# Four fillers in SBUF that move the start addresses of weights, streams and large buffers

## The chip, the cores and the metric

One core of a Trainium2 chip runs the whole program in one launch. The metric is the device time of one execution in microseconds (us). The three timed runs of the kernel before took 1480.95, 1481.67 and 1477.17 us; their median is 1480.95 us.

## The reference

The input is `x` of 64 graphs x 128 nodes x 256 features and one 128 x 128 adjacency. Four blocks follow one another, each with a layer norm, a ReLU and a residual:

```python
h = jnp.maximum(_layernorm(x, axis=-1), 0.0)
x = x + _L0_gnn_ref(h, W, a, beta, adj)            # graph attention: h @ W, masked scores, softmax, att @ h, ELU
h = jnp.maximum(_layernorm(x, axis=-1), 0.0)
x = x + _L1_gnn_ref(h, adj, weight, bias)          # (adj @ h) @ weight + bias
h = jnp.maximum(_layernorm(x, axis=-1), 0.0)
x = x + _L2_gnn_ref(h, adj, adj, w3, u3, w4, w5, u5, biases)   # gated update, 3 steps:
#   a = adj @ h;  z = sigmoid(w3 [a,a] + u3 h);  r = sigmoid(w4 [a,a] + u3 h)
#   hv = tanh(w5 [a,a] + u5 (r*h));  h = (1-z)*h + z*hv
h = jnp.maximum(_layernorm(x, axis=-1), 0.0)
x = x + _L3_gnn_ref(h, adj, Wq, bq, Wk, bk, Wv, bv, Wo, bo)    # 8-head masked attention
```

All data is float32.

## The kernel before

`x` stays in SBUF for the whole program (`x_stream`, 64 KB in each partition). The work goes in 16 groups of four graphs (512 tokens), and in four stages, one function each: `layer0`, `layer1`, `layer2`, `layer3`. Loops over groups are rolled; each engine has its program written out by hand, and semaphores alone hold the engines together.

**Two kinds of matmul.** In `layer0`, and wherever a tile is transposed or gathered over the adjacency (lines 292, 315, 332, 774, 969, 999, 1315), TensorE works on plain `F32` tiles. Where a weight is applied in the later stages, both operands are split into a high and a low part, which are declared `F32R`, and three products hi x hi, hi x lo and lo x hi are summed in PSUM. The profile prints both types as f32; the F32R matmuls are those of these lines:

- L785 `project` of `layer1`: the transposed tokens `yT` are stationary, `W1` moves, 256 columns.
- L959 `passes` of `layer2`: a 128 x 128 piece of `u3`, `w3`, `w4`, `w5` or `u5` is stationary, and the stream `hT_s`, `aT` or `rh_s` moves, 512 columns. A turn issues 60 of them (24 into `pR`, 12 into `pZ`, 24 into `pH`), there are 6 turns to a pair of groups and 8 pairs, so 48 turns.
- L860 `project_feature` (queries and keys: `wq`, `wk` stationary, the token stream moves, 512 columns), L869 `project_values` (the token stream stationary, `wv` moves, 256 columns) and L1378 `project_outputs` (`oT` stationary, `wo` moves, 256 columns) of `layer3`; the first group of L860 and L869 is issued at the end of `layer2`.

In `layer2`, VectorE and ScalarE turn the products into the next state between the turns of two interleaved groups; in `layer3` GpSimd subtracts the row maxima (L1529) and adds the output bias to `x` (L1541).

**Where a tile lies in SBUF.** `sb(...)` reserves SBUF in the order of the calls, and gives each tile a whole number of 32-byte pieces of every partition. Tiles made in a `with` block are given back at its end, so that `layer1`, `layer2` and `layer3` reuse the space of `layer0`. The tables that all stages share and the weights come first, in `build`:

```python
c.rstd, c.nmr = sb("rstd", [128, B]), sb("nmr", [128, B])
c.W0 = sb("W0", [128, C, D])
c.wa = sb("wa", [128, 2, C])
c.bias1, c.bias3 = sb("bias1", [128, D]), sb("bias3", [128, D])
c.W1 = pair("W1", [128, C, D])
```

`wa` takes 16 bytes of a partition and so a piece of 32; everything behind it begins 32 bytes behind a multiple of 64. Six biases of 8 bytes each stand between the weights and the first stream buffer `v`. Within `layer0` the tables `top`, `total` and `rtotal` stand ahead of `u`, `low`, `ex` and the raw weights, and within `layer3` three tables of the same names ahead of `probT`, `wide`, `spread`, `o` and `oT`. Inside a tile, every slice that is used as an operand of the F32R matmuls begins at a multiple of 512 bytes from the tile's start.

Of the kernel before, what the change touches and what calls it, by code (L numbers as in the profile page):

```python
# [216 lines left out]
def layer0(nc, t, c, gth):  # L217
# [5 lines left out]
    with ExitStack() as ctx:  # L223
        sb = lambda n, s, d=F32: ctx.enter_context(nc.sbuf_tensor("l0_" + n, s, d))
# [8 lines left out]

        rows_a, rows_b = sb("rows_a", [2, TOK]), sb("rows_b", [2, TOK])
        top, total, rtotal = sb("top", [128, GB]), sb("total", [128, GB]), sb("rtotal", [128, GB])
        u, low, ex = sb("u", [128, GB, D]), sb("low", [128, GB, D]), sb("ex", [128, GB, D])
        w_raw = {k: sb(f"raw_{k}", [128, C, 2 * D]) for k in ('w3', 'w4', 'w5')}
        u_raw = {k: sb(f"raw_{k}", [128, C, D]) for k in ('u3', 'u5')}
# [1010 lines left out]
def layer3(nc, c, att, out):  # L1249
# [8 lines left out]
    with ExitStack() as ctx:  # L1258
        sb = lambda n, s, d=F32: ctx.enter_context(nc.sbuf_tensor("l3_" + n, s, d))
# [4 lines left out]
        logit = sb("logit", [128, HR, M, N])  # L1264
        prob = [sb(f"prob{e}", [128, HR, M, N]) for e in range(2)]
        top, total, rtotal = (sb(n, [128, HR, M]) for n in ("top", "total", "rtotal"))
        probT = sb("probT", [128, HR, M * N])
        wide, spread, o = sb("wide", [128, M, HR, HD]), sb("spread", [128, M * N]), sb("o", [128, M * N])
        oT = [sb(n, [128, C, UB * N], F32R) for n in ("oT_hi", "oT_lo")]
# [372 lines left out]
def build(nc, t, out):  # L1642
    c = Chip()
    with ExitStack() as ctx:
        c.x = ctx.enter_context(nc.sbuf_tensor("x_stream", [128, B, D], F32))
        sb = lambda n, s, d=F32: ctx.enter_context(nc.sbuf_tensor(n, s, d))
        pair = lambda n, s: (sb(n + "_hi", s, F32R), sb(n + "_lo", s, F32R))
        c.ident, c.adj, c.adjT, c.mask = (sb(n, [128, N]) for n in ("ident", "adj", "adjT", "mask"))
        c.beta = sb("beta", [128, 1])
        c.eps, c.power, c.minus = (sb(n, [128, GB]) for n in ("eps", "power", "minus"))  # L1650
        c.x_landed = [ctx.enter_context(nc.semaphore(f"x_landed{g}")) for g in range(G)]
        c.rstd, c.nmr = sb("rstd", [128, B]), sb("nmr", [128, B])
        c.W0 = sb("W0", [128, C, D])
        c.wa = sb("wa", [128, 2, C])
        c.bias1, c.bias3 = sb("bias1", [128, D]), sb("bias3", [128, D])
        c.W1 = pair("W1", [128, C, D])
        c.w3, c.w4, c.w5, c.u3, c.u5 = (pair(n, [128, C, D]) for n in ("w3T", "w4T", "w5T", "u3T", "u5T"))
        c.wq, c.wk, c.wv, c.wo = (pair(n, [128, C, D]) for n in ("wq", "wk", "wv", "wo"))
        c.bz, c.br, c.bh, c.bq, c.bk, c.bv = (sb(n, [128, C]) for n in ("bz", "br", "bh", "bq", "bk", "bv"))
        c.v = sb("v", [128, GB, D])  # L1660
        c.settled_dve, c.settled_pool = (ctx.enter_context(nc.semaphore(n)) for n in ("settled_dve", "settled_pool"))
        prepare(nc, t, c)
        with ExitStack() as gated_start:
            with ExitStack() as banks:
                gth = Gather(nc, ctx, banks)
                layer0(nc, t, c, gth)
                att = Attention(nc, ctx)
                gat = Gated(nc, gated_start)
                layer1(nc, c, gth, gat)
            layer2(nc, c, gat, att)  # L1670
        layer3(nc, c, att, out)
# [14 lines left out]
```

## Time and profile before

| what | value |
|---|---|
| median of three runs | 1480.95 us (1477.17 to 1481.67) |
| the profiled execution, its own time | 1480.1 us |
| its span in the trace | 1478.2 us |
| TensorE (PE) busy | 1411.6 us, 95% |
| VectorE (DVE) / ScalarE (ACT) / GpSimd (POOL) busy | 1074.1 / 974.3 / 467.5 us |
| granted clock of TensorE, mean | 0.985 |

How to read it: the span is the time from the first to the last instruction, the time of the run has some 2 us around it. PE is busy while a matmul runs, and PEld while weights are loaded, beside it. Matmuls are pipelined: one takes some 0.39 us from its start to its end, but the next starts before that end, so what a matmul costs in a dense stretch is the distance from start to start and not its own length. The granted clock is given as a share: 1.00 is the 2.4 GHz level and 0.50 the 1.2 GHz level.

### The profile page before, as it was taken

What the parts mean: (1) busy time and instruction counts of PE and PEld (TensorE: products, weight loads), DVE (VectorE), ACT (ScalarE), POOL (GpSimd) and SP (SyncE); (2) the same over time, 40 slices, a digit from 0 to 9 for tenths busy, and PEclk for the clock granted to TensorE, in tenths of its full rate; (3) what the DMA queues carried; (4) which work ended last, traced back from release to release, by engine and by line L of the source; (5) the groups of instructions that cost most, each with busy time, mean ns of one, the idle gap of its engine ahead of it and who ended that gap; (6) DMA issues with size and microseconds to landing.
All of it is one profiled execution on the core that took longest, in us unless ns stands there. A gap on an engine that the chain in (4) does not pass through costs nothing. (4 is left out here: it accounts for less than half of the span.)

```text
span 1478.2 us, 27802 instructions
## 1 busy us (share of the span) xinstructions
PE 1411.6 (95%) x9561; PEld 1181.5 (80%) x9561; DVE 1074.1 (73%) x2017; ACT 974.3 (66%) x1826; POOL 467.5 (32%) x494
## 2 busy tenths in 40 slices
PE   4999969899999999999999999999997999999997
PEld 2666669888888888888888888888886888888886
DVE  3899989856665765756766657657566988888896
ACT  4888866555655555656556555556556888888885
POOL 2689968700000100100100001001004556566564
PEclk9999979999999999999999999999998999999999
DMA  9100000000000000000000000000000000000001
GB/s 291 53 0 0 0 1 1 1 1 1 0 1 0 0 0 0 0 0 0 0 0 0 0 0 0 0 0 1 1 1 1 30 21 21 28 21 28 22 22 37
DMA packets 23086, 21.63 MB, mean 15 GB/s; under 512 B 3328, under 2 KB 22144, under 8 KB 23040
## 3 DMA queue, kind: packets, MB, share of 16 engines
q1 hardware_dynamic: 23040, 21.05, 4.4%
q8 instruction: 25, 0.41, 0.1%
q14 instruction: 21, 0.17, 0.0%
HBM read 12.66 MB, written 8.39 MB: 14 GB/s over the span
## 5 line engine op out<-in xcount | busy, mean ns | idle before, releaser
L197 POOL TENSOR_TENSOR l_ve<-l_mv,eps 128x4 f32<-128x4 f32 x32 | 6.4, 200 | 788.0 <-DVE l_mv L189 787.9
L1177 DVE TENSOR_TENSOR l_aT_lo<-l_pT,l_aT_hi 128x512 fp32r<-128x512 f32 x94 | 63.6, 690 | 131.0 <-ACT l_aT_hi L1092 131.0
L1529 POOL TENSOR_TENSOR l_logit<-l_logit,l_top 128x512 f32<-128x512 f32 x128 | 131.8, 1041 | 62.1 <-DVE l_top L1573 56.4
L1568 DVE TENSOR_TENSOR l_logit<-l_pS,mask 128x512 f32<-128x512 f32 x128 | 84.7, 683 | 42.2 <-PE l_pS L1353 42.2
L1185 DVE TENSOR_TENSOR l_d<-l_hv,l_hT 128x1024 f32<-128x1024 f32 x48 | 58.9, 1226 | 77.2 <-ACT l_hv L1100 76.4
L1100 ACT ACTIVATE l_hv<-l_pH,bh 128x512 f32<-128x512 f32 x96 | 66.0, 688 | 71.2 <-PE l_pH L959 71.2
L1106 ACT ACTIVATE l_hT_hi<-l_hT 128x512 fp32r<-128x512 f32 x64 | 39.5, 633 | 103.1 <-DVE l_hT L1193 103.1
L1474 ACT ACTIVATE l_prob<-l_logit 128x512 f32<-128x512 f32 x128 | 80.6, 630 | 33.7 <-POOL l_logit L1529 31.2
L1092 ACT ACTIVATE l_aT_hi<-l_pT 128x512 fp32r<-128x512 f32 x94 | 54.2, 592 | 68.0 <-PE l_pT L999 68.0
L999 PEld LDWEIGHTS l_pT<-adjT,l_nat 128*128 128x128 f32 x752 | 90.4, 191 | 5.1
L999 PE MATMUL l_pT<-adjT,l_nat 128*128 128x128 f32 x752 | 91.5, 275 | 0.0
L1468 ACT ACTIVATE l_probT<-l_pT 128x512 f32<-128x512 f32 x128 | 69.5, 600 | 27.0 <-PE l_pT L1367 27.0
L1126 ACT ACTIVATE l_r<-l_pR,br 128x512 f32<-128x512 f32 x96 | 62.0, 680 | 37.4 <-PE l_pR L959 35.2
L1573 DVE TENSOR_REDUCE l_top<-l_logit 128x4 f32<-128x512 f32 x128 | 83.8, 675 | 0.0
L1214 DVE TENSOR_TENSOR l_rh<-l_r,l_hT 128x512 f32<-128x512 f32 x96 | 63.1, 685 | 25.4 <-ACT l_r L1126 25.4
L1589 DVE TENSOR_REDUCE l_total<-l_prob 128x4 f32<-128x512 f32 x128 | 79.9, 676 | 0.3 <-ACT l_prob L1474 0.3
L1220 DVE TENSOR_TENSOR l_rh_lo<-l_rh,l_rh_hi 128x512 fp32r<-128x512 f32 x96 | 61.9, 687 | 24.8 <-ACT l_rh_hi L1132 24.8
L959 PE MATMUL l_pR<-l_hT_hi,u3T_hi 128*128 128x512 f32 x192 | 76.3, 397 | 3.7 <-PEq L702 3.7
L959 PE MATMUL l_pH<-l_rh_hi,u5T_hi 128*128 128x512 f32 x192 | 79.7, 415 | 0.0
L959 PE MATMUL l_pH<-l_aT_hi,w5T_hi 128*128 128x512 f32 x192 | 79.6, 415 | 0.0
L1137 ACT ACTIVATE l_z<-l_z,bz 128x512 f32<-128x512 f32 x96 | 64.0, 719 | 22.1 <-DVE l_z L1227 22.1
L1367 PE MATMUL l_pT<-ident,l_prob 128*128 128x128 f32 x512 | 69.8, 280 | 8.2 <-ACT l_prob L1474 5.1
(259 smaller groups left out, 4559.4 us busy)
## 6 DMA issues: line engine op xcount, KB each, us to landing
x_stream<-in_x SPq DMA_DIRECT2D x16, 512.0 KB, 8.7
out<-x_stream SPq DMA_DIRECT2D x32, 256.0 KB, 2.1
l_raw_w<-in_L_gnn_w_w SPq DMA_DIRECT2D x3, 512.0 KB, 8.0
l_raw_u<-in_L_gnn_u_w SPq DMA_DIRECT2D x2, 256.0 KB, 8.6
a_bc<-in_L_gnn_a SPq DMA_DIRECT2D x1, 256.0 KB, 5.0
W<-in_L_gnn_W SPq DMA_DIRECT2D x1, 256.0 KB, 5.4
l_L_gnn_Wq<-in_L_gnn_Wq SPq DMA_DIRECT2D x1, 256.0 KB, 7.9
l_L_gnn_Wk<-in_L_gnn_Wk SPq DMA_DIRECT2D x1, 256.0 KB, 7.4
```

Of the source, the lines that this page charges most:

```text
L959: ins = pe.matmul(out[:], weight[wi][:, k, co * 128:co * 128 + 128], moving[mi][:, k, :], start=first and n == 0, stop=last and n == len(t ...
L999: last = pe.matmul(pT[k][:, b * N:b * N + N], nat[:, b, k * 128:k * 128 + 128], c.adjT[:], start=True, stop=True)
L1100: act.activation(hv[:, co, :], pH[co][:], ACT.Tanh, bias=c.bh[:, co:co + 1]).then_inc(hv_tanh, 1)
L1137: act.activation(z[:, co, :], z[:, co, :], ACT.Sigmoid, bias=c.bz[:, co:co + 1]).then_inc(z_sig, 1)
L1177: dve.tensor_tensor(aT[1][:, k, :], pT[k][:], aT[0][:, k, :].bitcast(F32), ALU.subtract).then_inc(a_lo_ready, 1)
L1367: last = pe.transpose(pT[r % 2][:, m * N:m * N + N], prob[p][:, r, m, :], c.ident[:])
L1468: act.activation(probT[:, r, :], pT[r % 2][:], ACT.Copy).then_inc(probT_ready, 1)
L1474: act.activation(flat(prob[p][:, r]), flat(logit[:, r]), ACT.Exp).then_inc(prob_ready, 1)
L1529: pool.tensor_tensor(logit[:, r], logit[:, r], bcast(top[:, r], N), ALU.subtract).then_inc(shifted, 1)
L1568: dve.tensor_tensor(logit[:, r], pS[r][:].rearrange("p (m n) -> p m n", n=N), bcast_mid(c.mask[:], M), ALU.add).then_inc(masked, 1)
L1573: dve.tensor_reduce(top[:, r], logit[:, r], AX.X, ALU.max).then_inc(top_ready, 1)
L1589: dve.tensor_reduce(total[:, r], prob[p][:, r], AX.X, ALU.add).then_inc(total_ready, 1)
```

## The change

Four tiles are reserved that nothing reads or writes. They move the start of what is reserved behind them; no instruction is added, removed or moved to another place on any engine.

```diff
@@ layer0
         top, total, rtotal = sb("top", [128, GB]), sb("total", [128, GB]), sb("rtotal", [128, GB])
+        sb("lead_rows", [128, 40])
         u, low, ex = sb("u", [128, GB, D]), sb("low", [128, GB, D]), sb("ex", [128, GB, D])
@@ layer3
         top, total, rtotal = (sb(n, [128, HR, M]) for n in ("top", "total", "rtotal"))
+        sb("lead_rows", [128, 16])
         probT = sb("probT", [128, HR, M * N])
@@ build
         c.wa = sb("wa", [128, 2, C])
+        sb("lead_weights", [128, 56])
         c.bias1, c.bias3 = sb("bias1", [128, D]), sb("bias3", [128, D])
...
         c.bz, c.br, c.bh, c.bq, c.bk, c.bv = (sb(n, [128, C]) for n in ("bz", "br", "bh", "bq", "bk", "bv"))
+        sb("lead_streams", [128, 32])
         c.v = sb("v", [128, GB, D])
```

Start addresses within a partition, as the built programs have them, in bytes behind a multiple of 256 (in brackets: behind a multiple of 64):

| tiles | before | after |
|---|---|---|
| `x_stream`, `ident`, `adj`, `adjT`, `mask` | 128 (0) | 128 (0) |
| `W0` | 0 (0) | 0 (0) |
| `bias1`, `bias3`, `W1`, `w3`, `w4`, `w5`, `u3`, `u5`, `wq`, `wk`, `wv`, `wo` (hi and lo) | 32 (32) | 0 (0) |
| `v`, `h`, `hT`, `hw`, `bhw`, `leak`, `e`, `prob`, `probT` of `layer0` | 224 (32) | 64 (0) |
| `u`, `low`, `ex` and the raw `w3`, `w4`, `w5` of `layer0` | 64 (0) | 64 (0) |
| `yT` of `layer1`; all buffers of `layer2` (`nat`, `hT`, `hT_s`, `aT`, `r`, `z`, `rh`, `rh_s`, ...) | 224 (32) | 64 (0) |
| `qT`, `kT`, `xn`, `hT`, `logit`, `prob` of `layer3` | 224 (32) | 64 (0) |
| `probT`, `wide`, `spread`, `o`, `oT` of `layer3` | 160 (32) | 64 (0) |

## Rows read from the trace of the kernel before

**Rows 1.** The page: span, and busy time of each engine.
```profile
span 1478.2 us, 27802 instructions
PE 1411.6 (95%) x9561; PEld 1181.5 (80%) x9561; DVE 1074.1 (73%) x2017; ACT 974.3 (66%) x1826; POOL 467.5 (32%) x494
```

**Rows 2.** Busy time by stretch: layer 0, 1, 2, 3; mean clock is PEclk.
```profile
core 0: us, PE busy (x) PEld busy (x) DVE busy (x) ACT busy (x) POOL busy (x), PEclk, DMA share, GB/s
0.00:210.00 210.00, 173.40 (x809) 122.49 (x809) 173.93 (x432) 156.96 (x360) 151.15 (x172) 0.95 0.19 61
210.00:290.00 80.00, 76.49 (x648) 76.33 (x648) 69.27 (x196) 51.44 (x98) 63.47 (x82) 0.98 0.00 1
292.00:1105.00 813.00, 812.97 (x4137) 675.37 (x4138) 522.94 (x863) 472.84 (x828) 40.58 (x60) 1.00 0.00 0
1105.00:1478.00 373.00, 348.75 (x3969) 307.31 (x3967) 306.46 (x525) 292.77 (x540) 211.47 (x180) 0.98 0.07 23
```

**Rows 3.** The same stretch of layer 2, instructions of L959 alone.
```profile
292.00:1105.00 813.00, 700.97 (x2880) 531.72 (x2880) 1.00 0.00 0
```

**Rows 4.** PE in order of time, layer 2: start us, length us, instruction.
```profile
700.12 0.39 PE L959 MATMUL l_pR<-l_hT_hi,u3T_lo 128*128 128x512 f32 x1
700.35 0.39 PE L959 MATMUL l_pR<-l_hT_hi,u3T_hi 128*128 128x512 f32 x1
...
704.79 0.39 PE L959 MATMUL l_pR<-l_aT_lo,w4T_hi 128*128 128x512 f32 x1
705.02 0.40 PE L959 MATMUL l_pR<-l_aT_hi,w4T_lo 128*128 128x512 f32 x1
705.26 1.04 PE L969 MATMUL l_pT<-ident,l_hT 128*128 128x128 f32 x8
```

**Rows 5.** PE in order of time, layer 1.
```profile
243.17 0.28 PE L785 MATMUL l_pZ<-W_hi,l_yT_lo 128*128 128x256 f32 x1
...
245.64 0.28 PE L785 MATMUL l_pZ<-W_hi,l_yT_lo 128*128 128x256 f32 x1
```

**Rows 6.** PE in order of time, layer 0: one row stands for eight matmuls.
```profile
105.37 1.89 PE L332 MATMUL l_pO<-l_hw,l_probT 128*128 128x256 f32 x8
```

**Rows 7.** Groups by line: busy us, mean ns of one.
```profile
L332 PE MATMUL l_pO<-l_hw,l_probT 128*128 128x256 f32 x128 | 31.0, 385 | 2.3 <-ACT l_probT L432 2.3
L969 PE MATMUL l_pT<-ident,l_hT 128*128 128x128 f32 x384 | 49.7, 272 | 0.0
```

**Rows 8.** The last matmuls: PE in order of time, and their stretch's busy times and clock.
```profile
1472.63 0.41 PE L1378 MATMUL l_pW<-wo_hi,l_oT_hi 128*128 128x256 f32 x1
...
1474.34 0.41 PE L1378 MATMUL l_pW<-wo_lo,l_oT_hi 128*128 128x256 f32 x1
1472.80:1474.60 1.80, 1.80 (x10) 1.65 (x8) 0.00 (x0) 0.00 (x0) 0.00 (x0) 0.50 0.00 0
```

**Rows 9.** PE in order of time, layer 3: output and value projections.
```profile
1208.41 0.28 PE L1378 MATMUL l_pW<-wo_hi,l_oT_lo 128*128 128x256 f32 x1
...
1209.59 0.28 PE L1378 MATMUL l_pW<-wo_lo,l_oT_hi 128*128 128x256 f32 x1
...
1211.54 0.28 PE L869 MATMUL l_pS<-wv_lo,l_hT_hi 128*128 128x256 f32 x1
...
1214.02 0.28 PE L869 MATMUL l_pS<-wv_lo,l_hT_hi 128*128 128x256 f32 x1
...
1218.56 0.29 PE L1378 MATMUL l_pW<-wo_hi,l_oT_lo 128*128 128x256 f32 x1
...
1219.76 0.28 PE L1378 MATMUL l_pW<-wo_lo,l_oT_hi 128*128 128x256 f32 x1
```

**Rows 10.** Weight loads behind the L1378 matmul that starts at 1209.59.
```profile
1209.47 0.19 PEld L1378 LDWEIGHTS l_pW<-wo_lo,l_oT_hi 128*128 128x128 f32 x1
1209.80 0.26 PEld L1393 LDWEIGHTS l_pO<-l_probT,v 128*32 128x32 f32 x11
```

**Rows 11.** Waits of PE within 1160:1440: total us, times, longest.
```profile
PE l_pS L1353 <- DVE l_hT_lo L1562: 4.9, 13, 0.5
```

**Rows 12.** VectorE groups by line: busy us, mean ns of one.
```profile
L1193 DVE TENSOR_TENSOR l_hT<-l_hT,l_d 128x512 f32<-128x512 f32 x96 | 61.6, 682 | 0.0
L1227 DVE TENSOR_TENSOR l_z<-l_pZ,l_rsum 128x512 f32<-128x512 f32 x96 | 61.4, 681 | 0.0
L1205 DVE TENSOR_TENSOR x_stream<-l_pT,x_stream 128x512 f32 (+1 forms) x32 | 20.5, 682 | 1.6 <-PE l_pT L969 1.6
```

## The prediction

> **What bounds the kernel now.** I read the page first: TensorE is busy 95% of the span, every other engine 73% or less [rows 1]. The busy times by stage come next. In layer 2, more than half of the span, TensorE is busy 812.97 of 813.00 us at the 2.4 GHz level (clock 1.00), while VectorE is busy 523 us and ScalarE 473 us [rows 2]. Nothing is waited for there that lasts, so a nanosecond per matmul is paid, or given back, in full. 2880 matmuls of one line, L959, hold 701 of those 813 us [rows 3]. Layer 1 is nearly as dense (76.5 of 80 us) and layer 3 less so (349 of 373 us); in layer 0 TensorE is busy 173 of 210 us, and VectorE as long [rows 2].
>
> So the third view is that of single matmuls in order of time, and the reader is to look at the distance between starts. From 700.12 to 705.02 us there are 21 steps: 4.90/21 = 0.2333 us for 512 columns [rows 4]. In layer 1, 21 steps from 243.17 to 245.64 make 0.1176 us for 256 columns [rows 5]. The difference is 0.1157 us for 256 columns, or 0.452 ns a column, and some 2 ns a matmul remain.
>
> Is that the engine's pace? Two other rows say that it is not. At the end of the program the clock falls to 0.50, and there the same L1378 matmuls of 256 columns start 1.71/8 = 0.2138 us apart [rows 8]: 0.835 ns a column at 1.2 GHz, which is 0.418 at 2.4 GHz. And plain F32 matmuls, at full clock, need two such steps a column: eight of 256 columns take 1.89 us with 0.385 for one, so (1.89 - 0.385)/7 = 0.215 us apart, and eight of 128 columns 1.04 us with 0.272 for one, so 0.110 us apart [rows 4, 6, 7]. That is 0.105 us for 256 steps, 0.41 ns a step, plus 2 to 4 ns a matmul. A 512-step matmul could thus be started every 0.216 us and a 256-step one every 0.109 us. The F32R matmuls lose **17.3 ns** in 512 columns and **8.6 ns** in 256. The loss grows with the columns, and vanishes at half clock; it looks like a moving operand that cannot be delivered fast enough at 4 bytes a step, and one step in thirteen is lost.
>
> It is not the load of the next weights: the L1378 matmul that starts at 1209.59 has the next load only at 1209.80, and takes the same 0.28 us as its neighbours, which have one under them [rows 9, 10].
>
> **The change, part by part.** No instruction is added, removed or moved. The fillers are never touched, so they cost no instruction and no transfer. What changes is where operands begin: all F32R operands, stationary and moving, begin 32 bytes behind a multiple of 64 before, and at a multiple of 64 after.
>
> *F32R matmuls.* No row of before shows one with a moving operand at a multiple of 64, so its price is bounded by the nearest rows. The lower bound of the pace is what F32 shows, 0.216 and 0.109 us; the upper one is the present pace plus what the worst row adds: the matmul at 705.02, under which weights are loaded that begin at the same 224 behind 256 as the stream that moves, is followed 0.24 us later where the rule is 0.233, so some 6 ns [rows 4]. I take the lower bound. The reason is that the loss belongs to the delivery of the moving operand alone, and that F32, which draws half as much per time, does not show it at the same odd start: `hw` in L332 begins at 224, as the streams do [rows 6, 7]. A delivery that is exactly used up by aligned pieces and loses a step whenever a piece crosses a boundary of 64 would look like this; one that is too slow at any start would too, and that is the first rival. Then:
>
> - layer 2: 2880 x 17.3 ns = 49.8 us, in full, since TensorE idles 0.03 us there [rows 2, 3]. VectorE's 523 us would then lie beside 763, so nothing else becomes the bound.
> - layer 1: 384 of L785 x 8.6 ns = 3.3 us.
> - layer 3, and the first group at the end of layer 2: 384 of L860 x 17.3 = 6.6 us, 768 of L869 and L1378 x 8.6 = 6.6 us, together 13.2. Here VectorE is busy 306 of 373 us, and PE already waits 0.36 us for `hT_lo` in each round of four graphs [rows 2, 11]; the value projections just ahead of that wait get shorter by 24 x 8.6 = 0.2 us, and VectorE does not. I take 9 and keep 0 and 13.2 as ends.
>
> Sum: 49.8 + 3.3 + 9 = 62 us, against the profiled execution's own 1480.1 us: **1418 us**. That execution lies 0.9 us below the median of the runs, which is nothing here.
>
> *F32 matmuls and transposes.* Their starts move too, but `W0`, at a multiple of 256, and `hw`, at 224, are both moving operands of the F32 kind, and the second has the pace of 0.215 us that its steps allow [rows 6, 7]. Nothing is taken, and nothing is left to lose but 1 to 2 us in layer 0.
>
> *VectorE, ScalarE, GpSimd.* A sum with `x_stream`, which begins at a multiple of 64 already, takes 682 ns; the same with tiles at 224 takes 681 and 682 [rows 12]. The start does not matter there: zero, and in layer 2 TensorE would hide it.
>
> **The page that speaks against it.** The Trainium skill, "SBUF — State Buffer", section Specifications (TRN2), says that SBUF is read in lines of 16 bytes, and that two accesses to a line give the full rate. Both 32 and 0 are multiples of 16, and four columns share a line; by that rule the sum is zero and the time stays 1480 us. The rows agree so far as F32 goes, but show a loss in F32R streams that do begin on such a line.
>
> **The rivals.** *1. The F32R pace is its own at any start* (no change). For it: the same 0.452 ns a column appears with a moving operand at 224 (L959) and at 32 (L785), with stationary ones at 32, 224 and 160 [rows 4, 5, 9], and 0.452 is the only pace that this type ever shows at full clock. Against it: all of these lie 32 behind a multiple of 64, so this is one test and not three. The time is 1480 us, within 1476 and 1485.
>
> *2. Part of the loss goes.* If only one of two crossings is spared, or the loss of a step moves to one in 25, 20 to 80% of 62 us remain: 1430 to 1468 us.
>
> *3. Slower: loads of weights meet the moving stream.* Before, a weight at 32 and a stream at 224 are 192 apart; after, 64. In layer 3 the output projection, whose stationary operand lies 128 from the moving one, runs unsteadily: ten steps in 1.20 us in one turn and in 1.18 in another, while the values, 64 apart the other way, keep 2.48/21 = 0.118 [rows 9]. And the load from the same offset costs some 6 ns [rows 4]. If the new distance met in this way in every L959 and L860 matmul, 3264 x 6 ns = 20 us and 1152 x 3 ns = 3 us would be added: 1503 us; it is measurable from 1.4 ns a matmul on (4.4 us over 3264). Against it: the distances 64 and 192 merely change places between L959 and L785, and both run steadily now.
> The Trainium skill, "TensorE: Matmul & The Clock Gate", section "Step-by-step: what each phase is for", says that TensorE reads its moving operand and its weights through two ports of their own, so that a load takes nothing from the running matmul; by that this rival is worth nothing. The 0.24 us behind 705.02 does not quite agree [rows 4].
>
> *4. The change does not do what it says* is excluded: the built program has the addresses of the table.
>
> **How the numbers follow.** Full removal 0.42, with a range of its own of 1412 (all of layer 3, and a little elsewhere) to 1432 (nothing of layer 3, a tenth of layer 2 lost); a part 0.05; no change 0.38; slower 0.15. The likeliest gives the time, 1418 us. A measurement of this kernel can tell some 0.3%, 4.4 us, from no change. The range reaches from 1412 over the partial cases to 1486, which takes in the whole of rival 1; rival 3 beyond 1486 and the far ends are left out, about 0.18. Faster by over 0.3%: 0.42 + 0.05 = 0.47; within: 0.38; slower: 0.15.
>
> **What would show it.** Right: in layer 2, starts of L959 0.216 us apart and the stretch shorter by some 50 us with TensorE still without idle time; L785, L869 and L1378 0.109 apart; F32 rows and VectorE's 681 ns as they were. Rival 1: 0.233 and 0.118 unchanged to the nanosecond. Rival 3: starts over 0.235, or unsteady as in the output projection. The forecast is wrong at its root if the pace stays and the time moves nevertheless, since then the addresses act on an engine that I priced at zero.

## The result, and the profile after

| | before | after |
|---|---|---|
| median of seven runs each | 1480.95 us (1477.17 to 1481.67) | 1468.97 us (1460.52 to 1472.38) |
| ratio, 95% interval | | 0.9921 [0.9897, 0.9946] |
| span of the profiled execution | 1478.2 us | 1467.2 us |
| TensorE busy | 1411.6 us | 1396.2 us |

The kernel is 0.8% faster, more than the 0.3% that a measurement can tell, but by 12 us and not by 62. The page has the same 27802 instructions. Line numbers grow by one from `layer0` on and by two in `layer3`, so L959 is L960 now, L785 L786, L860 and L869 L861 and L870, L1378 L1380.

Busy times by stage of the changed kernel, as in [rows 2], and under them the same stretch of layer 2 for L960 alone, as in [rows 3]:

```profile
0.00:213.00 213.00, 172.95 (x809) 122.32 (x809) 173.73 (x433) 157.28 (x360) 152.18 (x174) 0.96 0.19 60
213.00:293.00 80.00, 77.75 (x648) 77.59 (x648) 68.97 (x195) 51.56 (x98) 62.44 (x80) 0.96 0.00 1
295.00:1096.00 801.00, 801.00 (x4137) 677.28 (x4138) 523.32 (x863) 476.82 (x828) 40.27 (x60) 1.00 0.00 0
1096.00:1467.00 371.00, 344.36 (x3969) 304.33 (x3967) 306.56 (x525) 292.07 (x540) 211.76 (x180) 0.98 0.07 23
...
295.00:1096.00 801.00, 688.54 (x2880) 533.67 (x2880) 1.00 0.00 0
```

The reader is to see three things. Layer 2 takes 801 us where it took 813, TensorE has no idle time there in either, and L960's 2880 matmuls are 700.97 - 688.54 = 12.4 us shorter. VectorE, ScalarE and GpSimd do the same work in the same time to within 1%. Between the first matmuls of the stages (for layer 1 the first L785), layers 0 to 3 took 214.1, 78.0, 812.9 and 373.3 us before and take 216.8, 78.1, 801.1 and 371.3 us now: 11.8 us come from layer 2, 2.0 from layer 3, none from layer 1, and layer 0 is 2.7 us longer in this execution (below).

Single matmuls in order of time, layer 2 of the changed kernel, against [rows 4]:

```profile
697.09 0.39 PE L960 MATMUL l_pR<-l_hT_hi,u3T_lo 128*128 128x512 f32 x1
697.32 0.39 PE L960 MATMUL l_pR<-l_hT_hi,u3T_hi 128*128 128x512 f32 x1
...
701.67 0.39 PE L960 MATMUL l_pR<-l_aT_lo,w4T_hi 128*128 128x512 f32 x1
701.90 0.39 PE L960 MATMUL l_pR<-l_aT_hi,w4T_lo 128*128 128x512 f32 x1
702.13 1.03 PE L970 MATMUL l_pT<-ident,l_hT 128*128 128x128 f32 x8
```

From 697.09 to 701.90 there are 21 steps: 4.81/21 = 0.2290 us for 512 columns. It was 0.2333, and 0.216 was forecast. The steps come in threes of 226, 229 and 232 ns, where before each was 233. The last one before L970, under which `hT` is loaded as weights, now from 64 behind a multiple of 256 as the stream that moves, takes 0.23 us and no longer 0.24.

The same view of layer 1 and layer 3, against [rows 5, 9]:

```profile
245.97 0.28 PE L786 MATMUL l_pZ<-W_hi,l_yT_lo 128*128 128x256 f32 x1
...
247.97 0.28 PE L786 MATMUL l_pZ<-W_lo,l_yT_hi 128*128 128x256 f32 x1
...
1201.46 0.28 PE L870 MATMUL l_pS<-wv_hi,l_hT_hi 128*128 128x256 f32 x1
...
1203.72 0.28 PE L870 MATMUL l_pS<-wv_lo,l_hT_hi 128*128 128x256 f32 x1
...
1208.48 0.28 PE L1380 MATMUL l_pW<-wo_lo,l_oT_hi 128*128 128x256 f32 x1
...
1209.54 0.28 PE L1380 MATMUL l_pW<-wo_lo,l_oT_hi 128*128 128x256 f32 x1
...
1220.31 0.28 PE L1380 MATMUL l_pW<-wo_hi,l_oT_lo 128*128 128x256 f32 x1
...
1221.10 0.28 PE L1380 MATMUL l_pW<-wo_lo,l_oT_hi 128*128 128x256 f32 x1
```

L786 keeps its pace (17 steps in 2.00 us, 0.1176 each). The value projections L870 go from 0.118 to 0.113 us (20 steps in 2.26 us), and the output projections L1380 show two paces: in the first turn shown nine steps take 1.06 us, 0.118 each (0.1184 before), in the next seven take 0.79 us, 0.113 each. Of 31 turns in this execution 11 settle at the quick pace; over all turns the mean goes from 118.4 to 116.6 ns. What the prediction priced at zero did not move:

```profile
L1194 DVE TENSOR_TENSOR l_hT<-l_hT,l_d 128x512 f32<-128x512 f32 x96 | 61.6, 682 | 0.0
L1228 DVE TENSOR_TENSOR l_z<-l_pZ,l_rsum 128x512 f32<-128x512 f32 x96 | 61.4, 681 | 0.0
L970 PE MATMUL l_pT<-ident,l_hT 128*128 128x128 f32 x384 | 49.6, 272 | 0.0
```

These three groups have the times of [rows 7, 12].

### The profile page after: what moved, and what is told of

It reads as the page before. It is cut to its first block and busy times, and to the rows that moved or that the text cites. A ratio compares the mean times of both kernels' runs of the same rounds, so it can differ in the third digit from the quotient of the medians.

```text
span 1467.2 us, 27802 instructions
## 1 busy us (share of the span) xinstructions
PE 1396.2 (95%) x9561; PEld 1181.7 (81%) x9561; DVE 1073.8 (73%) x2017; ACT 978.2 (67%) x1826; POOL 467.3 (32%) x494
## 5 line engine op out<-in xcount | busy, mean ns | idle before, releaser
L197 POOL TENSOR_TENSOR l_ve<-l_mv,eps 128x4 f32<-128x4 f32 x32 | 13.9, 435 | 777.5 <-DVE l_mv L189 777.5
L960 PE MATMUL l_pH<-l_rh_hi,u5T_hi 128*128 128x512 f32 x192 | 79.8, 416 | 0.0
L960 PE MATMUL l_pR<-l_hT_hi,u3T_hi 128*128 128x512 f32 x192 | 76.3, 397 | 3.7 <-PEq L703 3.7
L960 PE MATMUL l_pH<-l_aT_hi,w5T_hi 128*128 128x512 f32 x192 | 79.5, 414 | 0.0
```

The lines of the kernel that those rows point to most:

```text
L960: ins = pe.matmul(out[:], weight[wi][:, k, co * 128:co * 128 + 128], moving[mi][:, k, :], start=first and n == 0, stop=last and n == len(t ...
```

## The experiments

Five theories were put against one another; the expectations name them by letter. **A**: the load of the next weights meets the stream that moves, and the distance between the two starts decides. **B**: the start of the moving operand alone (the prediction's). **C**: the start of the weights alone. **D**: a matmul and its own weights. **E**: the 4-byte stream has a pace of its own, whatever the starts. Edits of the kernel are shown against the changed kernel. In what follows the *distance* is the start of the moving operand minus that of the stationary one, modulo 256 bytes. In L959 it was 224 - 32 = 192 and is now 64 - 0 = 64; in L785 and L869 it was 64 and is now 192.

Three kernels measure the pace by itself. They load `x`, copy pieces of it into F32R tiles, run series of 24 matmuls, and store `x`; all of the computation is left out. The paces quoted are means over the last 18 steps of a series, record by record.

### Pace by start, first look

```python
...
for w in (0, 32, 64, 128):                       # start of the weights
    out += [layer2(w, m) for m in range(0, 512, 32)]    # m: start of the stream; the order of L959
...
```

> This kernel leaves out the whole computation (it copies x to the output) and issues 156 series of 24 F32R matmuls whose moving operand and weights begin where a list says: the same two operands 24 times, or the order of hi and lo of the gated layer (512 columns), of the value projection and of layer 1 (256 columns). Theory A, the load of the next weights meets the moving stream: the pace of a series depends on both starts, and with weights of 32 columns in place of 128, so that a load is a quarter as long, 512 columns take 218 us/1000 or less at any start. Theory B, the start of the moving operand alone: 0.233 us per 512 columns wherever it begins 32 behind a multiple of 64, 0.229 or less at multiples of 64, the same for all starts of the weights and with weights of 32 columns as well. Theory C, the start of the weights alone: the same with the weights' start in place of the stream's. The series with the starts of the kernel before must give 0.2333 and that with those of the changed kernel a repeating 0.232, 0.226, 0.229, or the series is not the same thing.

In these series 512 columns took 226.7 to 227.8 ns at a distance of 0, 228.9 at 64, and 233.2 to 234.4 at 32, 96, 128, 160, 192 and 224. A stream at one and the same start ran at either pace, by where the weights were: with both at 32 it took 226.7, as with both at 0. So B and C fall, each as a rule about one operand. No series came to 216; those with weights of 32 columns, for which A had expected 218 or less, took 231.6 to 240.0. One did not fit: in the exact addresses of the changed kernel, a distance of 64, the pace was 233.3; the second look, with each series begun alike, gave 228.9 for these. Two rows of 256 columns, at distances of 192 and 64:

```profile
225.64 2.99 PE L87 MATMUL odd<-stream,weights 128*128 128x256 f32 x24
...
236.97 2.89 PE L87 MATMUL odd<-stream,weights 128*128 128x256 f32 x24
```

They ran at 117.8 and 113.3 ns. All seven series of 256 columns at 192 took 117.8; of seven at 64 this one took 113.3 and the others 117.8.

### Either part alone

Weights at multiples of 256, streams at 224 as before:

```diff
-        sb("lead_rows", [128, 40])
...
-        sb("lead_rows", [128, 16])
...
-        sb("lead_streams", [128, 32])
+        sb("lead_streams", [128, 8])
```

> Weights alone moved to multiples of 256; streams and large buffers stay at 224 (160 in the last stage). Theory A (pace set by the distance of both starts): a pace of L959 that is neither 0.2333 nor the 0.2287 of the change, anywhere between 0.216 and 0.24. Theory B (start of the moving operand): L959 stays at 0.2333, L869 with its moving weights falls from 0.1178 to 0.1136; time 1479 us. Theory C (start of the weights as stationary operand): L959 falls to 0.2287, L869 stays; time 1469 us.

Measured: 1481.69 us, ratio 1.0003 [0.9987, 1.0018]; layer 2 took 812.4 us. Streams at 64, weights at 32 as before:

```diff
-        sb("lead_weights", [128, 56])
...
-        sb("lead_streams", [128, 32])
+        sb("lead_streams", [128, 24])
```

> Streams and large buffers alone moved to 64 behind multiples of 256; weights stay at 32. Theory A: again a pace of its own. Theory B: L959 falls to 0.2287, L869 stays at 0.1178; time 1470 us. Theory C: L959 stays at 0.2333, L869 falls to 0.1136; time 1480 us.

Measured: 1479.6 us, ratio 0.999 [0.9978, 1.0002]; layer 2 took 813.2 us, although every stream began at a multiple of 64. L960 alone in layer 2 of this kernel:

```profile
291.50:1104.50 813.00, 700.96 (x2879) 533.67 (x2880) 1.00 0.00 0
```

That is the 700.97 us of [rows 3]. Neither part is worth anything by itself (the distances are 224 and 32); together they are worth 12 us. This is what a distance does, and no rule about one operand. L869 ran at 116.5 ns with the weights alone moved, where B had 113.6 and C 117.8, and at 118.3 with the streams alone moved.

### Both at one start, even and odd

Weights and streams at multiples of 256:

```diff
-        sb("lead_streams", [128, 32])
+        sb("lead_streams", [128, 16])
```

> As the change, but the streams and large buffers begin at multiples of 256 too, so that both operands have the same start. Theory A: slower than the change, by up to 6 ns a matmul in L959 (0.2287 to 0.235; time 1469 to 1488 us). Theories B and C: as the change, 0.2287 and 1469 us.

Measured: 1467.08 us, ratio 0.9912 [0.9891, 0.9933]; layer 2 took 796.4 us, with 226.7 ns for 512 columns, where A had expected the same start to be the slower one. Then both 32 bytes behind a multiple of 64, where every operand lay before the change:

```diff
-        sb("lead_weights", [128, 56])
...
-        sb("lead_streams", [128, 32])
+        sb("lead_streams", [128, 16])
```

> The kernel before with streams and large buffers moved so that they begin 32 behind multiples of 256, as the weights do: the distance is 0, and nothing begins at a multiple of 64. Theory A (distance): L959 0.2267 and the gated layer 796 us as in the run with both at multiples of 256, time 1467 us. Theory B or any theory by which a start at a multiple of 64 is needed: 0.2333, 813 us, time 1481 us.

Measured: 1462.18 us, ratio 0.9878 [0.9849, 0.9907]; layer 2 took 797.4 us. L960 alone in layer 2 of this kernel:

```profile
291.00:1088.00 797.00, 684.31 (x2878) 534.29 (x2879) 1.00 0.00 0
```

The 512-column matmuls begin nowhere at a multiple of 64, and L960 takes 684 us, less than the change's 688.5. The start that the prediction asked for is not needed at all.

### Pace by distance, second look

The same kind of kernel, with each series behind eight plain F32 matmuls so that all begin alike, in steps of 8 bytes; then 256 columns, and bf16:

```python
...
out += [layer2(0, m) for m in range(0, 256, 8)]
...
out += [layer3(w, 256) for w in range(0, 256, 16)]     # 256 columns, the order of L869
...
out += [[(512, 128, 65536 + d, 65536)] * 24 for d in (0, 64, 128, 192)]      # bf16
```

> Again no part of the computation: 93 series of 24 matmuls, each behind eight plain F32 matmuls, as the layers have them. Distance means the start of the moving operand less that of the weights, modulo 256 bytes. Theory A (the load of the next weights meets the moving stream): distances in steps of 8 bytes give 0.2267 at 0, 0.2287 at 64 and 0.2333 at 192 as in the first list of series, and a smooth or stepped course between; two operand pairs in turn, each 0 from its own weights and 128 from the next ones, give 0.2335, and each 128 from its own and 0 from the next 0.2267. Theory D (the matmul's own weights matter): the other way round, 0.2267 and 0.2335. Theory E (the floor above 0.216 is the delivery of 4 bytes a column): bf16 operands of 512 columns give 0.216 at every distance, and weights of 32, 64, 96 and 128 columns give F32R the same pace. If the load of weights alone made the floor, 32 columns would give 0.220 or less, which the first list (0.2316 at distance 0) speaks against already. The 256-column series: 0.1166 to 0.1202 by distance, and 0.1133 where the series falls into the quick pattern that the changed kernel shows in L869.

One row stands for one series of 24; the order of time is that of the program. Distances 0 and 8, then 64 and 72, then 192, then 256 columns at 0, 64 and 192, and bf16 at 0 (one of its 24 records is missing):

```profile
47.44 5.72 PE L96 MATMUL odd<-stream,weights 128*128 128x512 f32 x24
54.69 5.83 PE L96 MATMUL even<-stream,weights 128*128 128x512 f32 x24
...
106.34 5.76 PE L96 MATMUL odd<-stream,weights 128*128 128x512 f32 x24
113.64 5.88 PE L96 MATMUL even<-stream,weights 128*128 128x512 f32 x24
...
224.24 5.85 PE L96 MATMUL odd<-stream,weights 128*128 128x512 f32 x24
...
429.76 3.12 PE L96 MATMUL odd<-weights,stream 128*128 128x256 f32 x24
...
448.28 3.07 PE L96 MATMUL odd<-weights,stream 128*128 128x256 f32 x24
...
485.30 2.98 PE L96 MATMUL odd<-weights,stream 128*128 128x256 f32 x24
...
607.12 5.13 PE L90 MATMUL odd<-stream_half,weights_half 128*128 128x512 bf16 x23
```

Step by step, 512 columns took 226.9 ns at 0, 228.9 at 64, 230.0 at 104, 233.3 at 192, and 230.9 to 235.6 elsewhere; the profile's whole rows differ in the same way (5.72, 5.76, 5.85 us). Here 256 columns have another best distance: 113.3 ns at 192, 114.8 at 112, 117.8 at 64, 118.4 at 128, 120.0 at 0. The kernel has paces from this table: before, L869 at 64 ran at 117.8 and L1378 at 128 at 118.4; now L870 at 192 runs at 113.5. But L786, at 192 as well, keeps 117.8 in nearly all turns of the three profiles that have it there, L1380 at 192 runs at either pace by the turn, and the first look had 117.8 at 192: a distance allows more than one steady pattern. What ran just before seems to pick one; no run here isolates that.

The distance is not all, either: with both operands at 16 bytes behind a multiple of 256 the pace was 230.0 ns, and with both at 4 it was 238.0, where both at 0 gave 226.9. Tiles of this kernel begin at multiples of 32 and do not meet this. The pairs in turn that were to tell A from D fitted neither: 228.4 and 229.9 ns where 226.7 and 233.5 were expected. Nor did weights of 32 to 128 columns take one pace, as E had expected: 228.1 to 231.7 ns at a distance of 0, and 228.1 to 233.3 at 192.

bf16 takes 215.8 ns at each of its distances where no record is missing between two others, so the 0.216 us that the F32 rows had implied is a pace of TensorE, but no F32R series reached it.

### Is the load to blame? Weights of one column

```python
...
for wide in (1, 4, 16, 32, 128):                       # columns of the weights
    out += [[(512, wide, m, 0)] * 24 for m in range(0, 256, 32)]
for wide in (1, 128):
    for m in (0, 192):
        out += [[(cols, wide, m, 0)] * 24 for cols in (128, 256, 384, 512)]
...
```

> A kernel that leaves the computation out and stores x: 62 series of 24 F32R matmuls, each behind eight plain F32 matmuls of 128 columns. Weights of 1, 4, 16, 32 and 128 columns under streams of 512 columns at starts of 0 to 224 in steps of 32; then streams of 128, 256, 384 and 512 columns with weights of 1 and of 128 columns, at distances of 0 and 192; then weights of 128 and of 1 column in turn; then bf16. Theory A (each load of the next weights takes read time from the stream, at a distance that decides how much): with weights of 1 column the loss goes, and 512 columns start every 216 to 220 ns at every distance. Rival E (the stream of 4-byte values is delivered at its own pace, and the weights' start only sets where it begins): 1 column gives what 128 columns give, 227 to 235 ns, and bf16 with 1 column 215.8. On the size: if the loss is per column, 128, 256, 384 and 512 columns lie on a line of 0.44 to 0.455 ns a column with 0 to 3 ns beside it; if it is a fixed loss for each load of weights, the line has 0.417 ns a column and 13 to 20 ns beside it.

The kernel holds 68 series. Rows again: weights of 1 column at distances 0, 32 and 192; weights of 128 columns at 0, 32, 64 and 192; 256 columns with weights of 1 column at 0 and 192, and with weights of 128 columns at 0 and 192; bf16 with 1 column:

```profile
47.75 5.80 PE L98 MATMUL odd<-stream,weights 128*1 128x512 f32 x24
55.09 5.80 PE L98 MATMUL even<-stream,weights 128*1 128x512 f32 x24
...
91.81 5.80 PE L98 MATMUL odd<-stream,weights 128*1 128x512 f32 x24
...
282.81 5.72 PE L98 MATMUL odd<-stream,weights 128*128 128x512 f32 x24
290.07 5.84 PE L98 MATMUL even<-stream,weights 128*128 128x512 f32 x24
297.46 5.75 PE L98 MATMUL odd<-stream,weights 128*128 128x512 f32 x24
...
326.91 5.84 PE L98 MATMUL odd<-stream,weights 128*128 128x512 f32 x24
...
344.95 2.98 PE L98 MATMUL even<-stream,weights 128*1 128x256 f32 x24
...
366.00 3.12 PE L98 MATMUL even<-stream,weights 128*1 128x256 f32 x24
...
388.40 3.12 PE L98 MATMUL even<-stream,weights 128*128 128x256 f32 x24
...
410.75 2.98 PE L98 MATMUL even<-stream,weights 128*128 128x256 f32 x24
...
494.93 5.34 PE L92 MATMUL even<-stream_half,weights_half 128*1 128x512 bf16 x24
```

With weights of 1 column the pace of 512 columns is 231.1 to 231.8 ns at all eight starts, and the same with 4 and with 16 columns; one repeat of distance 0 gave 228.9. With 128 columns it is 227.2, 228.9, 233.2 to 234.4 by the distance. A load of 1 column still takes 83 ns in the trace, against 188 for 128 columns, so the load is shorter and not gone. But the loss against 216 stays when the load shrinks: A falls as its explanation, and E stands for the larger part of it. What a load of 128 columns does to 512 is move the pace by up to some 5 ns to either side of 231.7: better at 0 and 64, worse at most others.

With 1 column, 128 columns that move took 60.0 ns and 512 took 231.1 at a distance of 192: (231.1 - 60.0)/384 = 0.446 ns a column and 3 ns beside it. A fixed price for each load would have cost 128 columns the same 15 ns as 512; a quarter of bf16's 215.8 is 54, which leaves 6. So the loss grows with the columns, as the prediction had read from [rows 4, 5]. The widths between do not lie on the line: 256 columns took 113.3 ns at a distance of 0 and 120.0 at 192 with weights of 1 column, and the other way round, 120.1 and 113.3, with weights of 128. For 256 columns, then, the starts, or the pattern that a series falls into, matter even under the shortest load, which neither A nor E explains. The series with wide and narrow weights in turn (229.8 to 233.6 ns) do not tell whether it is a matmul's own load or the next one that counts; that stays open.

### A distance for each kind, and the change once more

The 512-column matmuls get a distance of 0, the 256-column ones 192:

```diff
-        c.W1 = pair("W1", [128, C, D])
+        c.W1, c.wv, c.wo = (pair(n, [128, C, D]) for n in ("W1", "wv", "wo"))
+        sb("lead_still", [128, 16])
...
-        c.wq, c.wk, c.wv, c.wo = (pair(n, [128, C, D]) for n in ("wq", "wk", "wv", "wo"))
+        c.wq, c.wk = (pair(n, [128, C, D]) for n in ("wq", "wk"))
...
-        sb("lead_streams", [128, 32])
+        sb("lead_streams", [128, 16])
```

> W1, wv and wo, which move with 256 columns, begin at multiples of 256; w3 to u5, wq and wk, which stay under 512 columns, and the streams begin 64 bytes behind such. So the 512-column matmuls have both operands at a distance of 0, and the 256-column ones a distance of 192. If the distance of the two starts alone decides: L960 starts every 226.7 ns instead of 228.7, layer 2 takes 796 us (801 in the change), L861 226.7, the 256-column matmuls 113.3 in the steady pattern or 117.8 in the other; the whole 1461 to 1466 us, a ratio of 0.988 to 0.991. If multiples of 64 or 256 matter by themselves: 228.7 stays, and 1469.

Measured: 1465.48 us, ratio 0.9897 [0.9883, 0.9912]; layers 0 to 3 took 213.3, 76.8, 796.6 and 373.2 us. Layer 2 came as expected, and so did the value projections (113.6 ns). The output projections split again, 14 of 31 turns at the quick pace and most others at 117.8, L786 stayed at 117.7, and layer 3 was no shorter than before the change, at a mean granted clock of 0.97 there against 0.98 before.

The change itself, and the kernel with both at 32, on the chip of this one:

> The change itself once more, so that it stands on the same chip as the two others of this call: 1469 us, a ratio of 0.990 to 0.994, and in layer 2 801 us with 228.7 ns for 512 columns under every theory. If its layer 0 takes some 214 us as before, and not 217, the 2.7 us that layer 0 was longer belong to the dips of the clock there and not to the addresses.

> Weights and streams both 32 bytes behind a multiple of 64, once more, beside the change on the same chip. By the distance of the starts: 226.7 ns in layer 2, 796 to 798 us there, the whole 1462 to 1467, so 2 to 7 us faster than the change although no operand begins at a multiple of 64. If the start at a multiple of 64 were worth anything by itself, the change would be the faster one.

Measured: the change 1468.84 us, ratio 0.992 [0.9907, 0.9932], its layers 212.1, 76.8, 802.4 and 370.8 us; both at 32: 1464.61 us, ratio 0.989 [0.9876, 0.9904], layers 211.7, 77.6, 796.3 and 375.8 us. The kernel with no F32R operand at a multiple of 64 is the faster one: the intervals just do not meet, and layer 2 is 6.1 us shorter. In the two profiled executions its layer 3 gave 5.0 us of this back, at a clock of 0.96 there against 0.98, and with the 256-column matmuls at a distance of 0 (L870 119.3 ns, against 113.6). The change's layer 0 took 212.1 us here and 216.8 in the first profile, with the same addresses: the 2.7 us there lie within what one program gives and are no sign of an effect of the change.

## Why the prediction missed

**What held.** TensorE bounds layer 2, so a nanosecond per matmul is given back in full there: 2880 x (233.3 - 228.9) = 12.7 us by the paces, 12.4 in the busy time of L960, 11.8 in the length of the stage, with no new bound behind it. No instruction was added, and the price of zero for VectorE and F32 held (681 and 682 ns, 272 ns). In layer 3 the paces freed 4.1 ns in each of 384 L861 (233.3 to 229.2), 3.9 in 384 L870 and 1.8 in 384 L1380, together 3.8 us; the stage was 2.0 us shorter in the first profile, at a clock of 0.98 before and after, and 2.5 in the second. The prediction had taken 9 of 13.2, a larger share. In the kernel with a distance for each kind the paces were as quick and the stage took 373.2 us, at a clock of 0.97; what the paces are worth to this stage is not shown. That the loss grows with the columns held as well, and that it vanishes at half clock: the last L1380 matmuls of the changed kernel start 1.07/5 = 0.214 us apart, as in [rows 8]. That it lies in the delivery of a 4-byte operand fits, since bf16 does not lose it and weights of 1 column do not spare it; but no run separates the width of the operand from its type, so the delivery is argued and not shown.

**What failed** is the term "I take the lower bound": the price of an F32R matmul at 0.216 and 0.109 us. Its reason was that the loss belongs to the start of the moving operand alone, with a step lost whenever a piece crosses a boundary of 64. The runs show no such boundary: with weights of 1 column 512 columns keep to 231.1 to 231.8 ns at eight starts, and both operands at 32 run as fast as both at 0. With weights of 128 columns 226.7 is the best seen. Of 17.3 ns, 4.4 were to be had by the change and 6.6 at all; the term of 49.8 us measured 11.8, the 3.3 of layer 1 measured none, and the 9 of layer 3 2.0. The bound itself, 0.216 us for 512 steps, was real, as bf16 shows, but it was read from matmuls of another type. (The eight F32 matmuls of [rows 6] are eight records of four: the kernel issues 64 at L332 and [rows 7] count 128. So a plain F32 matmul takes four steps a column there, two in each record; the price of a step stands.)

That the change was faster at all is luck. It was made to move every operand to a multiple of 64, and that is not what helped: distances of 128 and 192 are between multiples of 64 too, and at both 512 columns take 233.3 ns, as before the change. The fillers happened to leave a distance of 64.

The sentence "it is not the load of the next weights" is half of the failure. It rested on the length of one matmul without a load under it, 0.28 us like its neighbours [rows 9, 10]. That length runs from a start to a modelled end and is no distance between starts, so the row decided nothing. The runs with narrow weights do: most of the loss is not the load's. But a load has an effect: with loads of 128 columns the two starts together decide between 226.7 and some 235 ns. The unsteady output projection and the 0.24 us step [rows 4, 9] had pointed there, and the prediction used them for the slower rival alone, where the same mechanism could as well give time back.

**The rivals.** Rival 1's pace of its own is what F32R has in the main, but it is not fixed to the nanosecond. Rival 2 (1430 to 1468), which was given 0.05, comes nearest in size, by the wrong cause. Rival 3 named the mechanism, the distance of the two starts, and had its sign wrong: 64 is a better distance than 192 for 512 columns. Its counter-argument, that the two distances merely change places between L959 and L785, missed that the two need not answer alike: for 512 columns 64 is 4.4 ns better than 192, while L785 kept its 117.8 ns. Rival 4 stays excluded.

The Trainium skill, "SBUF — State Buffer", section Specifications (TRN2), which the prediction set against the change, agrees with the runs in that no start of the moving operand was worth anything alone (231.1 to 231.8 ns for 512 columns at eight multiples of 32, with weights of 1 column). The sum of zero that the prediction drew from it did not follow, because of the distance. "TensorE: Matmul & The Clock Gate", section "Step-by-step: what each phase is for", has the load take nothing from the running matmul; the measurement differs, with 226.7 to some 235 ns for 512 columns by the distance under loads of 128 columns, against 231.1 to 231.8 at eight starts under loads of 1.

## What to carry to other kernels

A pace that is slower than another type's is no loss that can be won back until a run of that same type has shown the faster one; the nearest row of another type bounds the price but should not be taken as the likeliest value. Where F32R matmuls bound a stage, the start of the stationary operand against that of the moving one is worth measuring in a series of 24 matmuls, for each number of columns by itself, before any filler is placed: here the best distance was worth 16 us of layer 2, and either part of the change alone nothing. Begin the series as the kernel begins them, since at one distance 256 columns ran at 113.3 or at 117.8 ns. Price an alignment by pairs of operands, not by operands.

## What the runs showed of the hardware

F32R and bf16 stream at different paces with the same columns: 231.7 and 215.8 ns for 512 with weights of 1 column, at full clock. The Trainium skill, "TensorE: Matmul & The Clock Gate", section "Back-to-back issue gap", gives 512/2.4 + 2.5 = 215.8 ns for a warm matmul by itself; the bf16 series agree with it to the tenth, the F32R ones of 512 columns lie 11 to 24 ns above (226.7 to 240.0).

Several steady F32R paces are close to whole multiples of 6.67 ns over one or three matmuls: 34 x 6.67 = 226.7, 35 x 6.67 = 233.3, 103 x 6.67 / 3 = 228.9, 17 x 6.67 = 113.3 and 18 x 6.67 = 120.0. But the steady 230.0 ns at a distance of 104 is none, and over three matmuls such multiples lie only 2.2 ns apart, so this may be chance. Why 0 and 64 suit 512 columns, and why 256 columns have two patterns, no run here settles.

One program can hold different patterns at the same addresses, in one execution: the output projection of the changed kernel settled at some 113.5 ns in 11 of 31 turns of the first profile and in 20 of 32 of the second (the change once more), and at 117.8 in the others.
